# A fused attention and feed-forward kernel: the transposes of x2 move from TensorE to VectorE, and the last down products of a group are held back

### What is the reference?

```python
x = x + jnp.tanh(g_xattn[0]) * _L0_xattn_ref(_layernorm(x), ctx_2048, ctx_2048, ...)
x = x + jnp.tanh(g_ffn[0]) * _L0_ffn_ref(_layernorm(x), ...)

def _L0_ffn_ref(x, gate_w, up_w, down_w, gate_s, up_s, down_s):
    xf = x.reshape(b * s, h)                                  # 2048 x 512
    g = jnp.einsum('th,ih->ti', xf, gate_w) * gate_s          # 2048 x 1408
    u = jnp.einsum('th,ih->ti', xf, up_w) * up_s
    hdn = jax.nn.silu(g) * u
    out = jnp.einsum('ti,hi->th', hdn, down_w) * down_s       # 2048 x 512
    return out.reshape(b, s, -1)
```

### Which lines change?

x2 of groups 1 to 3 is normed in chunk 4 of the group before (all four b), and VectorE transposes it in chunks 5 to 8, four instructions in each. Each instruction takes 32 partitions and 32 of every 128 columns, turns 16 blocks of 32x32, and writes them to 32 partitions of a new buffer `x2T_sb`. In chunk 9, ScalarE and VectorE make the high and low parts from that buffer, into the pair of buffers that the running group does not use. TensorE's transposes at the group's end are gone; the down products of chunks 8, 9 and 10 all come behind gate and up of chunk 10. The loops over the middle groups are written out on all three engines.

```diff
+        x2T_sb = at("x2T_sb", 144 * KB, [GB, H, S])
+        x2h_sb = [at(f"x2h_sb{i}", kb * KB, [H, GB, S], F32R) for i, kb in enumerate((184, 152))]
+        x2l_sb = [at(f"x2l_sb{i}", kb * KB, [H, GB, S], F32R) for i, kb in enumerate((192, 160))]
...
-            def C_end(g, short):
-                for b in (0, 1):
-                    if b == 0:
-                        pe.wait_ge(hdl_ok, CH * g + CH - 1)
-                    pe.wait_ge(x2n_ok, GB * (g + 1) + b + 1)
-                    x2T_tile(x2n_sb[:, b, :], bank(GU_BANKS[1][b]))
-                down(g, CH - 2, short)
-                for b in (2, 3):
-                    if b == 2:
-                        pe.wait_ge(hdl_ok, CH * g + CH)
-                    pe.wait_ge(x2n_ok, GB * (g + 1) + b + 1)
-                    x2T_tile(x2n_sb[:, b, :], bank(GU_BANKS[0][b - 2]))
-                down(g, CH - 1, short)
...
             def C_group(g, first=False, last=False, short=False):
                 for c in range(CH - 1 if last else CH):
                     gate_up(g, c, first, short)
-                    if 0 < c < (CH - 2 if last else CH - 1):
+                    if 0 < c < CH - 2:
                         down(g, c - 1, short)
                 if last:
                     C_last_end(g, short)
                 else:
-                    C_end(g, short)
+                    for c in range(CH - 3, CH):
+                        down(g, c, short)
...
-            def x2_hi(g, b, src):
-                act.wait_ge(x2t_mm, GB * g + b + 1)
-                nc.scalar.activation(x2h_sb[:, :, b, :], src.rearrange("p (k s) -> p k s", k=H), ACT.Copy
-                                     ).then_inc(x2h_ok, 1)
+            def x2_hi(g, b):
+                if g == 0:
+                    act.wait_ge(x2t_mm, b + 1)
+                    src = bank(O_BANK0 + b).rearrange("p (k s) -> p k s", k=H)
+                else:
+                    act.wait_ge(x2t_ok, GB * GB * g)
+                    src = x2T_sb[:, b]
+                nc.scalar.activation(x2h_sb[g % 2][:, :, b, :], src, ACT.Copy).then_inc(x2h_ok, 1)
...
+                    if not last and c == CH - 2:
+                        for b in range(GB):
+                            x2_hi(g + 1, b)
...
-                else:
-                    for b in range(GB):
-                        x2_hi(g + 1, b, bank(GU_BANKS[1 - b // 2][b % 2]))
...
-            def x2_lo(g, b, src):
+            def x2_lo(g, b):
                 dve.wait_ge(x2h_ok, GB * g + b + 1)
-                nc.vector.tensor_tensor(x2l_sb[:, :, b, :], src.rearrange("p (k s) -> p k s", k=H),
-                                        x2h_sb[:, :, b, :].bitcast(F32), ALU.subtract).then_inc(x2l_ok, 1)
+                src = x2T_sb[:, b] if g else bank(O_BANK0 + b).rearrange("p (k s) -> p k s", k=H)
+                nc.vector.tensor_tensor(x2l_sb[g % 2][:, :, b, :], src,
+                                        x2h_sb[g % 2][:, :, b, :].bitcast(F32), ALU.subtract).then_inc(x2l_ok, 1)
+
+            def x2_turn(i, j):
+                rows, cols = slice(i * SQ, (i + 1) * SQ), slice(j * SQ, (j + 1) * SQ)
+                nc.vector.transpose(x2T_sb[cols, :, :, rows].rearrange("p b k s -> p (b k) s"),
+                                    x2n_sb[rows].rearrange("p b (k d) -> p (b k) d", k=H)[:, :, cols]
+                                    ).then_inc(x2t_ok, 1)
...
-                    if not last and c in (8, 9):
-                        if c == 8:
-                            dve.wait_ge(x2t_mm, GB * (g + 1))
-                            dve.wait_ge(rstd2_ok, 2)
-                            if not first:
-                                dve.wait_ge(fin_ok, GB * g)
-                        x2_norm(x2n_sb, g + 1, 2 * (c - 8))
-                        x2_norm(x2n_sb, g + 1, 2 * (c - 8) + 1)
+                    if not last and c == GROUPS:
+                        dve.wait_ge(rstd2_ok, 2)
+                        if not first:
+                            dve.wait_ge(fin_ok, GB * g)
+                        for b in range(GB):
+                            x2_norm(x2n_sb, g + 1, b)
+                    if not last and GROUPS < c <= GROUPS + GB:
+                        dve.wait_ge(x2n_ok, GB * (g + 2))
+                        for i in range(GB):
+                            x2_turn(i, c - GROUPS - 1)
+                    if not last and c == CH - 2:
+                        for b in range(GB):
+                            x2_lo(g + 1, b)
```

More of the change, by code:

```diff
@@ L85 @@
 HALF = NT // 2
+SQ = 32
 def build(nc, x, ctxT, WhT, Wh, wg, wo, wffn, smalls, down_s, mask, out):
@@ L133, in build @@
         z_sb = at("z_sb", 184 * KB, [GB, D])
-        x2h_sb = at("x2h_sb", 184 * KB, [H, GB, S], F32R)
-        x2l_sb = at("x2l_sb", 192 * KB, [H, GB, S], F32R)
+        x2T_sb = at("x2T_sb", 144 * KB, [GB, H, S])
+        x2h_sb = [at(f"x2h_sb{i}", kb * KB, [H, GB, S], F32R) for i, kb in enumerate((184, 152))]
+        x2l_sb = [at(f"x2l_sb{i}", kb * KB, [H, GB, S], F32R) for i, kb in enumerate((192, 160))]
         a_hi = at("a_hi", 198 * KB, [H, P], F32R)
@@ L196, in build @@
         std2_ok, rstd2_ok = sem("std2_ok"), sem("rstd2_ok")
-        x2n_ok, x2t_mm, x2h_ok, x2l_ok = (
-            sem("x2n_ok"), sem("x2t_mm"), sem("x2h_ok"), sem("x2l_ok"))
+        x2n_ok, x2t_mm, x2t_ok, x2h_ok, x2l_ok = (
+            sem("x2n_ok"), sem("x2t_mm"), sem("x2t_ok"), sem("x2h_ok"), sem("x2l_ok"))
         gate_mm, up_mm, silu_ok = sem("gate_mm"), sem("up_mm"), sem("silu_ok")
@@ L575, in gate_up @@
                             bank(GU_BANKS[c % 2][j]),
-                            x2h_sb[:, k, :, :].rearrange("p b s -> p (b s)"),
-                            x2l_sb[:, k, :, :].rearrange("p b s -> p (b s)"),
+                            x2h_sb[g % 2][:, k, :, :].rearrange("p b s -> p (b s)"),
+                            x2l_sb[g % 2][:, k, :, :].rearrange("p b s -> p (b s)"),
                             c, cols, start=(k == 0), stop=(k == H - 1), short=short)
@@ L589, in gate_up_half @@
                             bank(GU_BANKS[half][j])[:, 0:HALF],
-                            x2h_sb[:, k, b, :].rearrange("p b s -> p (b s)"),
-                            x2l_sb[:, k, b, :].rearrange("p b s -> p (b s)"),
+                            x2h_sb[g % 2][:, k, b, :].rearrange("p b s -> p (b s)"),
+                            x2l_sb[g % 2][:, k, b, :].rearrange("p b s -> p (b s)"),
                             c, cols, start=(k == 0), stop=(k == H - 1), short=short)
@@ L637, in C_group @@
                 else:
-                    C_end(g, short)
+                    for c in range(CH - 3, CH):
+                        down(g, c, short)
             def C_all(short):
[L641 to L644, removed]
+                for g in range(GROUPS):
+                    C_group(g, first=g == 0, last=g == GROUPS - 1, short=short)
             pe.wait_ge(flag_ok, 1)
@@ L794, in _ @@
             for b in range(GB):
-                x2_hi(0, b, bank(O_BANK0 + b))
+                x2_hi(0, b)
             def C_group(g, first=False, last=False):
@@ L828, in C_group @@
                                              ACT.Copy).then_inc(hdh_ok, 1)
-                else:
-                    for b in range(GB):
-                        x2_hi(g + 1, b, bank(GU_BANKS[1 - b // 2][b % 2]))
[L833 to L836, removed]
+            for g in range(GROUPS):
+                C_group(g, first=g == 0, last=g == GROUPS - 1)
         @block.vector
@@ L1036, in _ @@
             for b in range(GB):
-                x2_lo(0, b, bank(O_BANK0 + b))
+                x2_lo(0, b)
             residual(GROUPS - 1, 3)
@@ L1083, in C_group @@
                     last_chunk_half(g, 1)
-                else:
-                    for b in range(GB):
-                        x2_lo(g + 1, b, bank(GU_BANKS[1 - b // 2][b % 2]))
                 def scale(b):
@@ L1110, in C_group @@
                         dve.wait_ge(dsg_ok, 1)
-                    dve.wait_ge(x2t_mm, GB * (g + 2))
                     for b in range(GB):
                         scale(b)
[L1115 to L1118, removed]
+            for g in range(GROUPS):
+                C_group(g, first=g == 0, last=g == GROUPS - 1)
 def decay_mask():
```

### What did one profiled run look like?

The page is one execution under the profiler, slowest core; times in us unless marked ns, Lnnn a source line. Parts: engine busy times, 40 slices in busy tenths (PEclk is TensorE's granted clock), DMA queues, the critical chain, the costliest instruction groups (busy, mean ns, idle before and its releaser), DMA issues.

```text
span 418.7 us, 5377 instructions
## 1 busy us (share of the span) xinstructions
PE 407.7 (97%) x2010; PEld 340.0 (81%) x2010; DVE 198.9 (48%) x372; ACT 165.2 (39%) x278; POOL 65.1 (16%) x57
## 2 busy tenths in 40 slices
PE   6999999999999979999999999999999999999995
PEld 4889889887888858888888888888888888888884
DVE  0861707046888979375235522236422236322234
ACT  3727264557869834324223222223222223322230
POOL 0372230409414000000000400000400001300002
PEclk9999999999999999999999999999999999999999
DMA  7893938164406000000000200000200000200002
GB/s 233 320 352 109 394 100 332 71 208 194 150 20 282 0 3 3 0 0 2 0 0 2 100 0 2 0 2 0 100 0 0 0 0 0 102 1 0 2 0 100
DMA packets 8260, 33.33 MB, mean 80 GB/s; under 512 B 1024, under 2 KB 1280, under 8 KB 7424
## 3 DMA queue, kind: packets, MB, share of 16 engines
q1 hardware_dynamic: 8240, 33.05, 21.6%
HBM read 28.85 MB, written 12.85 MB: 100 GB/s over the span
## 4 chain that ended last, share of the span: by engine, by line
PE 96%; DMA 1%; DVE 1%; issue 0%; SPq 0%; ACT 0%
PE ps L552 19%; PE ps L551 19%; PE ps L559 9%; PE ps L558 9%; PE ps L338 8%; PE ps L340 8%; PE ps L339 8%; PE ps L357 3%; PE ps L410 3%; PE ps L467 2%; PE ps L495 2%; PE ps L366 2%; DMA ctx_sb<-in_ctxT 1%; PE ps L378 1%; PE ps L444 1%; DVE x_sb L1099 0%
## 5 line engine op out<-in xcount | busy, mean ns | idle before, releaser
L551 PE MATMUL ps<-x2h_sb,w_sb 128*128 128x512 f32 (+1 forms) x360 | 137.8, 384 | 0.0
L552 PE MATMUL ps<-x2l_sb,w_sb 128*128 128x512 f32 (+1 forms) x360 | 137.7, 384 | 0.0
L1061 DVE SCALAR_TENSOR_TENSOR ps<-ps,small,silu_sb 128x512 f32<-128x512 f32 x43 | 32.6, 759 | 114.6 <-PE ps L552 112.3
L551 PEld LDWEIGHTS ps<-x2h_sb,w_sb 128*128 128x128 f32 x360 | 67.6, 188 | 13.9 <-DVE x2l_sb L964 0.5
L552 PEld LDWEIGHTS ps<-x2l_sb,w_sb 128*128 128x128 f32 x360 | 67.6, 188 | 13.4
L558 PE MATMUL ps<-w_sb,hd_sb 128*128 128x512 f32 x176 | 69.1, 392 | 0.0
L559 PE MATMUL ps<-w_sb,hd_sb 128*128 128x512 f32 x176 | 68.6, 390 | 0.0
L806 ACT ACTIVATE silu_sb<-ps,small 128x512 f32<-128x512 f32 x43 | 29.7, 690 | 83.4 <-PE ps L552 83.4
L813 ACT ACTIVATE hd_sb<-ps 128x512 fp32r<-128x512 f32 x43 | 25.8, 600 | 85.7 <-DVE ps L1061 85.7
L330 POOL TENSOR_TENSOR x_sb<-sum_sb,x_sb 128x512 f32<-128x512 f32 x14 | 17.6, 1291 | 264.9 <-DVE sum_sb L1090 264.9
L1064 DVE TENSOR_TENSOR hd_sb<-ps,hd_sb 128x512 fp32r<-128x512 f32 x43 | 29.8, 692 | 30.1 <-ACT hd_sb L813 30.1
(11 more groups left out here) (108 smaller groups left out, 512.0 us busy)
## 6 DMA issues: line engine op xcount, KB each, us to landing
w_copy<-in_wffn SPq DMA_DIRECT2D x11, 768.0 KB, 9.9
w_sb<-w_copy SPq DMA_DIRECT2D x11, 768.0 KB, 6.0
out_x<-x_sb SPq DMA_DIRECT2D x15, 256.0 KB, 2.0
x_sb<-in_x SPq DMA_DIRECT2D x3, 1024.0 KB, 13.5
ctx_sb<-in_ctxT SPq DMA_DIRECT2D x3, 1024.0 KB, 4.9
ctx_sb<-in_ctxT SPq DMA_DIRECT2D x2, 512.0 KB, 6.6
x_sb<-in_x SPq DMA_DIRECT2D x2, 512.0 KB, 8.5
wg_raw<-in_wg SPq DMA_DIRECT2D x1, 1024.0 KB, 10.3
```

The lines of the kernel that those rows point to most:

```text
L551: pe.matmul(dst, w_sb[c][:, cols], x_hi, start=start, stop=False)
L552: return pe.matmul(dst, w_sb[c][:, cols], x_lo, start=False, stop=stop)
L1061: nc.vector.scalar_tensor_tensor(u, u, small[:, US0 + c:US0 + c + 1], silu_sb[:, c % 2, :], ALU.mult, ALU.mult).then_inc(hd_ok, 1)
```

### How fast was the old version?

| | |
|---|---|
| time, median of 3 | 422.22 us (421.33 to 422.57) |
| profiled execution, its own time | 420.89 us |
| its span | 418.7 us |
| TensorE matmul busy | 407.7 us (97%) |
| VectorE busy | 198.9 us (48%) |
| ScalarE busy | 165.2 us (39%) |
| GpSimd busy | 65.1 us (16%) |
| granted TensorE clock, mean | 0.998 |

### What happened to the run time?

Faster: a run takes 1.5% less time than it did.

The kernel after takes 416.27 us, median of four runs (414.63 to 417.43); the kernel before, in the same comparison, 421.97 us (421.33 to 422.57, four runs). The quotient of the two medians is 0.9865; the ratio estimated from the runs is 0.9853, with a 95% interval of 0.9828 to 0.9877: faster by 1.3 to 1.5%. The profiled execution took 416.30 us, its span is 414.2 us.

The account below looks back on a forecast made before the run. TensorE was taken to bound the feed-forward phase, with VectorE's added transposes hidden. The sum was 422.2 - 5.2 (transposes removed) + 0.3 (waits) = 417.3 us, range 415.8 to 420.0.

Parts of the forecast that it names:

- the booked wait: At the ends of groups 0 to 2: 0.1 us allowed per group for a wait, 0.3 us in the sum.
- The removal: Ends of groups 0 to 2: TensorE's x2 transposes leave the chain, 3 x 1.74 = 5.2 us saved.
- The price of a VectorE transpose: Chunks 5 to 8: 0.54 to 0.76 us each, four 2.2 to 3.0 us; up to 0.83 us each is hidden.
- the 111.7 us that the forecast named: Feed-forward phase: VectorE idles 111.7 us waiting for the up product, so added work is free while it fits beside a chunk.
- The group's end: After chunk 9: VectorE needs 7.0 us while TensorE has 7.4 us of matmuls; this just fits.
- The way to slower: Chunks 5 to 8: transposes at 1.15 us each cause waits of 14 us, for 431 us; chance of slower 0.08.

### Why was the prediction right in its mechanism, and which step failed?

The main cause of the faster time is the one that was forecast: TensorE bounds the feed-forward phase, and the transposes of x2, three times sixteen, no longer stand in its stream. The forecast took their time off, booked 0.3 us for new waits, and came to 417.3 us; the step that failed is the booked wait, which measured nothing. The phase, from the first gate matmul to the start of the last down matmul, fell from 244.9 to 239.4 us, by 5.5 us; with the transposes put back on TensorE as work that nobody reads, and everything else of the change kept, it was 244.8 us again, and the kernel took 422.5 us.

- **The removal, forecast at 5.2 us.** In the trace before, each of six blocks of eight holds 0.79 us and lengthens the next step by 0.09 us, 5.3 us together. The remaining 0.2 us is in slightly shorter steps about the groups' ends, where VectorE, ScalarE and the loops all changed; writing out the loops alone left the phase at 244.9 us, so it isn't they. Which of the others it is was not tried.
- **The price of a VectorE transpose, forecast between 0.54 and 0.76 us.** It took 0.70 us, 0.73 us from one to the next: four are 2.9 us, below the 3.3 us that a chunk leaves. That price was borrowed from other passes of 512 elements, since no row of the kernel before showed a transpose on VectorE; that it fitted was in part luck. Leaving all 48 out changed the phase by nothing (239.4 us), so they are hidden in full. The change spends 16 instructions on 512 tokens, 11.6 us of VectorE in place of 1.75 us of TensorE, and it pays since VectorE stood idle: of the 111.7 us that the forecast named, 109.3 us were waits for TensorE. The Trainium skill, "VectorE: DVE Perf Modes", section "The three transpose paths", says that a VectorE transpose turns 32x32 blocks each by itself and not a 128x128 tile at once. The trace agrees as far as it goes: each of the 48 instructions turns sixteen such blocks on 32 partitions, and the kernel puts the tile together by where it writes them.
- **The group's end, forecast as a close fit, with 0.3 us allowed for waits.** This is the step that failed: no wait came, and the 0.3 us measured 0. The low part of the last chunk was written 0.44 us ahead of TensorE's need; the sum had put it at 0.4 us and then booked a wait nonetheless. That the two agree is luck: from the product of chunk 9 to the low part of chunk 10 VectorE took 6.55 us where the sum had 7.0, and TensorE came to its need 6.99 us after the same start where the sum had 7.4, so both terms were about 0.4 us too long. The fit depends on the down products held back: with one of them back in its old place the phase was 2.3 us longer, a wait at each of three groups' ends.
- **The way to slower, a transpose too dear for a chunk.** The forecast gave it 1.15 us per transpose and 14 us in all. The mechanism is real: with six transposes per chunk in place of four, which is nearly the same load (4.4 us per chunk against 4.6), VectorE's arrears made TensorE wait 11.0 us and the phase grew by 17.2 us, the rest of it mostly from a granted clock that fell behind the waits. The price was simply not that high.
- **The size of the whole.** The forecast was a gain of 4.9 us; the phase gained 5.5 us. Between the two lie the 0.3 us booked for waits, the 0.2 us of shorter steps, for which the sum had no term, and 0.1 us of the transposes, which made 5.3 us and not 5.2. The medians differ by 5.7 us (421.97 to 416.27 us), a time within the range of 415.8 to 420.0 us; the ratio of 0.9853 makes it 6.2 us and a time of 415.77 us, just outside its lower end. That ratio's interval, 5.2 to 7.3 us, holds the 5.5 us. Whatever goes beyond 5.5 us lies outside the phase. The sum has no term for the 170 us ahead of it, but they aren't fixed: the phase began between 167.7 and 172.4 us in the profiles of the seven kernels run here, though the change edits nothing ahead of it, and 25 runs of the kernel before spread over 4.2 us (419.30 to 423.53). That this spread makes up the rest is likely and not shown.

### What carries over to other kernels?

Where one engine is busy without a gap, a piece of work taken out of its stream is worth just the slots it held, and another engine can do the same piece at several times the cost for nothing, as long as it fits beside each chunk, or what is late is made up before the busy engine needs the result. Compute the fit at the tightest place, the group's end: here 0.4 us to spare there decided between a gain of 5.5 us in the phase and one of 3.2 us, and work moved on TensorE's side (products held back) made the room. A difference of 1% is best read from the stage that the change touches, since the whole time can spread by as much from run to run.

### What did the runs show of the hardware?

- A TensorE transpose of 128x128 4-byte elements is recorded as 270 to 273 ns but holds its engine about 0.11 us in a row of sixteen (1.75 us). The Trainium skill, "TensorE: Matmul & The Clock Gate", section "PE-mode transpose", gives about 275 ns for 128x128 bf16 elements in one kernel's context. The duration recorded here lies near that; for an engine that bounds the time, it is the 0.11 us that count.
- TensorE's granted clock fell to 0.50, the lower of its two levels (1.2 GHz), soon after waits of 2.3 us, and matmul steps then took 0.43 us instead of 0.23: with six VectorE transposes per chunk it did so at the end of each of the three groups. Behind the wait at the end of the attention phase, 2.4 to 2.8 us long, it fell in four of the seven profiled kernels and not in the other three, and the longest of these waits (2.80 us, the kernel before) is one behind which it did not fall. Such a fall cost 1.6 us there.
- A VectorE transpose of 32 partitions by 512 4-byte elements took 689 to 707 ns in all 48 cases, whether it wrote to its own 32 partitions or to 32 others, about as long as a two-input pass over 128 partitions with as many elements each (684 ns).
